# Preparation of a four-layer graph network: records written whole, loads on two queues, two buffers in the column loop

### What is the reference?

```
x += l2norm(segment_sum(h[src] @ Wm + bm, dst) + h @ Ws + bs)            # Wm, Ws from 16 bases
x += segment_sum(h[src] @ W_rel[edge_type], dst)                         # 16 relations
x += (h + A h + A A h + A A A h) / 4,  A[dst, src] = edge_weight         # 3 hops
x += segment_sum(relu(mlp(h[src], h[dst], edge_attr_8)) * (h @ Wsrc)[src], dst) + h @ Wtgt
```

### What was edited?

- `rec1f` (13 x 385 words per partition: source rows, targets, types, base number) and `rec2f` (13 x 513 words) lie in SBUF as they do in DRAM. In `rec_d` the base number moves ahead of the attributes, so its first 385 words are one piece. Each array is written by one transfer. The five and four field transfers and the two 4 B transfers are gone.
- Because the fields of a record lie next to each other, `dst`, `etype` and `eweight` are loaded in pieces of 128 words instead of 1664; `src` still goes to a whole row (`src_raw`).
- Each array has its own padding fill and its own count of `zero_ok`. SP loads `dst` and `src`. ACT's queue loads `etype`, `x`, `eweight`, then writes `start_d`, waits for it, loads `startB`, and only then comes to its first square root.
- DVE works out `start` before the positions; the one-hot counts come right after, PE's counting and index steps move ahead of the projection, and the copy of the tile indices (L1126 to L1128) behind the first two `tiles_of`.
- The first projection leaves through `stage0` (in `ev`), not through `TO`, which now holds `rec2f`.
- In the column loop `eo`, `fld16` and `blki` have two buffers, with semaphores `stair_o[h]` and `attr_o[h]`, so a turn waits for the turn before last. ACT waits for `rec2_out` ahead of the loop, DVE too.
- POOL no longer waits for `attr_s`; SP waits for it after `blkR` is issued, ACT before the second projection.

```diff
-            for dstb, a in ((dstI, dst), (srcI, src), (wI, eweight.bitcast(I32)), (tyI, etype)):
-                sp.dma_start(dstb[0:FULL, :], a[0:FULL * STEPS].rearrange("(p j) -> p j", j=STEPS)).then_inc(s_["edges_in"], 16)
...
+        def load_edges(eng, view, a, semaphore):
+            eng.dma_start(view[0:FULL], a[0:FULL * STEPS].rearrange("(p c j) -> p c j", c=NC, j=P)).then_inc(semaphore, 16)
...
+            load_edges(sp, rec1i[:, :, P:2 * P], dst, s_["edges_in"])
+            sp.wait_ge(s_["zero_ok"], 2)
+            load_edges(sp, src_raw, src, s_["edges_in"])
...
-            for f, b in enumerate((srcI, dstI, tyI)):
-                sp.dma_start(rec_d.rearrange("(p c) j -> p c j", c=NC)[:, :, f * P:(f + 1) * P],
-                             b.rearrange("p (c j) -> p c j", j=P)).then_inc(s_["rec_out"], 16)
...
+            sp.wait_ge(s_["tiles_ok"], 1)
+            sp.wait_ge(s_["types_in"], 48)
+            sp.dma_start(rec_d.rearrange("(p c) j -> p c j", c=NC)[:, :, 0:RW1], rec1i).then_inc(s_["rec_out"], 16)
+            sp.wait_ge(s_["weights_in"], 48)
+            sp.dma_start(rec2_d.rearrange("(p c) j -> p c j", c=NC), rec2f).then_inc(s_["rec2_out"], 16)
...
-                sp.dma_start(attr_s[bass.ds(c * (P // G), P // G), :, :, :].rearrange("g q (t a) e -> (g q t) (a e)", t=2), eo).then_inc(s_["attr_out"], 16)
+                sp.dma_start(attr_s[bass.ds(c * (P // G), P // G), :, :, :].rearrange("g q (t a) e -> (g q t) (a e)", t=2), eo[h]).then_inc(attr_o[h], 16)
...
-            pool.wait_ge(s_["attr_out"], 16 * NC)
-            pool.wait_ge(s_["rec2_out"], 16 * 5)
+            pool.wait_ge(s_["rec2_out"], 16)
             matrix_rows(0, 0)
...
+            act.wait_ge(s_["zero_ok"], 3)
+            load_edges(act, rec1i[:, :, 2 * P:3 * P], etype, s_["types_in"])
+            act.wait_ge(s_["zero_ok"], 5)
+            act.dma_start(Xv[:, 0:NFULL, :], x[0:NFULL * P, :].rearrange("(b p) f -> p b f", p=P)).then_inc(s_["x_in"], 16)
+            act.dma_start(Xv[0:NREST, NFULL, :], x[NFULL * P:N, :]).then_inc(s_["x_in"], 16)
+            load_edges(act, rec2f[:, :, 3 * P:4 * P], eweight, s_["weights_in"])
+            act.wait_ge(s_["tiles_ok"], 1)
+            act.dma_start(start_d.rearrange("(p c) -> p c", c=NC), start[:]).then_inc(s_["start_out"], 16)
+            act.wait_ge(s_["start_out"], 16)
+            act.dma_start(startB, start_d.rearrange("(u s) -> u s", u=1).to_broadcast([P, STEPS])).then_inc(s_["start_in"], 16)
             std(0, LN_SPLIT)
...
-                wait(act, s_["attr_out"], c * 16)
-                act.copy(eo.rearrange("p (a e) -> p a e", a=EA),
+                act.wait_ge(attr_o[h], c * 8 + (16 - 8 * h))
+                act.copy(eo[h].rearrange("p (a e) -> p a e", a=EA),
...
-            dve.memset(X[:], 0.0)
-            dve.memset(dstI, PAD_DST)
+            dve.memset(rec1i[:, :, P:2 * P], PAD_DST).then_inc(s_["zero_ok"], 1)
...
-                wait(dve, s_["stair_out"], c * 32)
+                dve.wait_ge(stair_o[h], c * 16 + (32 - 16 * h))
```

More of the change, by code:

```diff
@@ L47, in gnn_kernel @@
     LN_SPLIT = 3 * BG
-    RW = (3 + EA) * P + 1
+    RW1 = 3 * P + 1
+    RW = RW1 + EA * P
     EDGE = 2
@@ L221, in gnn_kernel @@
         blkf = sb("blkf", [P, 1])
[L222 to L225, removed]
+        blki = sb("blki", [P, 2], I32)
+        eo = (TO[:, 0:EA * P], TO[:, EA * P:2 * EA * P])
+        fld = TO[:, 2 * EA * P:2 * EA * P + 3 * P]
+        fld16 = [TO[:, 2 * EA * P + 3 * P + h * P // 2:2 * EA * P + 3 * P + (h + 1) * P // 2].bitcast(I16) for h in range(2)]
+        stage0 = ev[:].rearrange("p u f -> p (u f)")[:, 0:BG * D]
+        zeros = recb[:].rearrange("p h j -> p (h j)").bitcast(I32)
         ps = [ctx.enter_context(nc.psum_tensor(f"ps{i}", [P, 512], F32)) for i in range(8)]
@@ L257, in gnn_kernel @@
         stair_g = [sem(f"stair_g{h}") for h in range(2)]
+        stair_o = [sem(f"stair_o{h}") for h in range(2)]
+        attr_o = [sem(f"attr_o{h}") for h in range(2)]
         block = ctx.enter_context(nc.Block())
@@ L700, in _ @@
             std(0, LN_SPLIT)
+            for h in range(2):
+                act.wait_ge(attr_o[h], 16 * (NC // 2 + 2 - h))
             turn(1, 4)
@@ L776, in _ @@
             pe.matmul(ps[7][:, 0:2], lower[:], tot[:], start=True, stop=True).then_inc(s_["base_mm"], 1)
+            pe.wait_ge(s_["beg_oh"], 1)
+            for c in range(NC):
+                ins = pe.matmul(ps[7][0:KP, P:2 * P], ohH[:, c, :], ohL[:, c, :], start=c == 0, stop=c == NC - 1)
+            ins.then_inc(s_["beg_ps"], 1)
             pe.wait_ge(s_["mlp_in"], 16 * 20)
@@ L790, in _ @@
             pe.matmul(ps[3][0:EA, D:2 * D], Ae[:], W1t[:, 2 * D:3 * D], start=True, stop=True).then_inc(s_["mlp_mm"], 1)
+            pe.wait_ge(s_["off_in"], 1)
+            pe.matmul(ps[6][0:KP, 0:1], lower[0:KP, 0:KP], begs[:, 0, P - 1:P], start=True, stop=True).then_inc(s_["off_ps"], 1)
+            pe.wait_ge(s_["tile_in"], 1)
+            pe.transpose(ps[5][:, 0:KP], begs[:, 1, :], ident[0:KP, 0:KP]).then_inc(s_["tile_ps"], 1)
             def project(n, w, width, k):
@@ L873, in _ @@
             pe.wait_ge(s_["proj_mv"], NJ * BG)
[L875 to L882, removed]
             pe.wait_ge(s_["tix_ok"], 2)
@@ L1019, in _ @@
             dve.memset(zeroP[:], 0.0)
-            chain(dve.memset(H[:], 1.0))
-            dve.sem_inc(s_["zero_ok"], 1)
+            dve.memset(H[:].rearrange("p (b f) -> p b f", f=DA)[:, :, D:DA], 1.0).then_inc(s_["zero_ok"], 1)
             dve.wait_ge(s_["pool_const"], 8)
@@ L1029, in _ @@
             dve.sem_inc(s_["const_ok"], 1)
[L1031 to L1039, removed]
-            chain(dve.tensor_scalar(srcI, srcI, P - 1, None, ALU.bitwise_and))
-            chain(dve.scalar_tensor_tensor(srcI, srcI, float(NB), hi, ALU.mult, ALU.add))
-            dve.sem_inc(s_["src_rows"], 1)
-            dv = dstI.rearrange("p (c j) -> p c j", j=P)
+            pv, cv, dstv, srcv = rec2f[:, :, 0:P], rec2f[:, :, P:2 * P], rec2f[:, :, 2 * P:3 * P], rec1i[:, :, 0:P]
+            dv, df = rec1i[:, :, P:2 * P], dstv
+            dve.wait_ge(s_["edges_in"], 16 * 6)
+            chain(dve.tensor_copy(dstv, dv))
             dve.tensor_scalar(edgeB[:, 0, :], dv[:, :, 0], 7, None, ALU.logical_shift_right)
@@ L1059, in _ @@
                 chain(dve.tensor_tensor(start2[:, c:c + 1], start2[:, c - 1:c], cnt2[:, c - 1:c], ALU.add))
-            dve.tensor_tensor(q2[:], df[:, :, 0], start2[:], ALU.subtract)
-            chain(dve.tensor_tensor(q[:], blo[:], start[:], ALU.subtract))
-            dve.sem_inc(s_["pc_ok"], 1)
-            dve.sem_inc(s_["tiles_ok"], 1)
+            dve.tensor_tensor(rec2f[:, :, 4 * P], df[:, :, 0], start2[:], ALU.subtract)
+            dve.tensor_tensor(rec1f[:, :, 3 * P], blo[:], start[:], ALU.subtract)
+            chain(dve.tensor_scalar(pv, src_raw, 1.0 / KC, 0.5 / KC - 0.5, ALU.mult, ALU.add))
+            chain(dve.tensor_scalar(pv, pv, 12582912.0, None, ALU.add))
+            chain(dve.tensor_scalar(pv, pv, 12582912.0, None, ALU.subtract))
+            dve.scalar_tensor_tensor(cv, pv, -float(KC), src_raw, ALU.mult, ALU.add)
+            hi = TMP[:, 0:STEPS].bitcast(I32).rearrange("p (c j) -> p c j", j=P)
+            dve.tensor_scalar(hi, src_raw, 7, None, ALU.logical_shift_right)
+            chain(dve.tensor_scalar(srcv, src_raw, P - 1, None, ALU.bitwise_and))
+            chain(dve.scalar_tensor_tensor(srcv, srcv, float(NB), hi, ALU.mult, ALU.add))
+            dve.sem_inc(s_["tiles_ok"], 1)
+            chain(dve.tensor_copy(s2i[:, 1, :], start2[:]))
+            dve.tensor_scalar(s2i[:, 0, :], s2i[:, 1, :], 7, None, ALU.logical_shift_right)
+            chain(dve.tensor_scalar(s2i[:, 1, :], s2i[:, 1, :], P - 1, None, ALU.bitwise_and))
+            chain(dve.tensor_copy(s2f[:], s2i[:]))
+            for half, oh, w in ((0, ohH, KP), (1, ohL, P)):
+                ins = dve.tensor_tensor(oh, s2f[:, half, :].rearrange("p (c u) -> p c u", u=1).to_broadcast([P, NC, w]),
+                                        iotaN[:, 0:w].rearrange("p (u n) -> p u n", u=1).to_broadcast([P, NC, w]), ALU.is_equal)
+            ins.then_inc(s_["beg_oh"], 1)
             parts = [0]
@@ L1086, in _ @@
             layernorm(0, LN_SPLIT)
+            dve.wait_ge(s_["beg_ps"], 1)
+            dve.tensor_tensor_scan(begs[:, 0, :], ps[7][0:KP, P:2 * P], zeroP[:], 0.0, ALU.add, ALU.add).then_inc(s_["off_in"], 1)
             dve.wait_ge(s_["w_in"], 16 * 5)
@@ L1095, in _ @@
             layernorm(LN_SPLIT, NB)
[L1097 to L1104 removed]
+            dve.wait_ge(s_["off_ps"], 1)
+            chain(dve.tensor_copy(offs[:], ps[6][0:KP, 0:1]))
+            dve.tensor_scalar(begs[:, 1, :], begs[:, 0, :], offs[:, 0:1], -1.0, ALU.add, ALU.add).then_inc(s_["tile_in"], 1)
             dve.wait_ge(s_["start_in"], 16)
@@ L1161, in _ @@
             tiles_of(1, 1)
+            dve.wait_ge(s_["tile_ps"], 1)
+            chain(dve.tensor_copy(tcolAll[:], ps[5][:, 0:KP]))
```

(3 more changed lines are left out.)

111 lines of the change are left out of this document (43 added, 68 removed).

### What does the profiler show before the change?

How to read it: one execution, slowest core, us unless ns; L and a number is a source line. 1 busy time by engine, 2 the same in 40 slices (tenths; PEclk the granted TensorE clock), 3 DMA queues, 4 the chain that set the end, 5 groups by cost and what they waited for, 6 DMA issues and landing times.

```text
span 8539.8 us, 133569 instructions
## 1 busy us (share of the span) xinstructions
PE 5791.4 (68%) x42197; PEld 4230.6 (50%) x42197; DVE 4682.3 (55%) x10280; ACT 1529.0 (18%) x4329; POOL 4978.0 (58%) x5265
## 2 busy tenths in 40 slices
PE   2177777777768555555554477777777777787777
PEld 1166666666653555545554222222235555555555
DVE  3388898898981676666674200000015555555555
ACT  1111111111112111111110000000013333333333
POOL 0277777777751777777777510111107777777776
PEclk9565565555565666666665599999976666666666
DMA  5555555555543444444443499999963333333332
GB/s 100 94 92 90 89 93 90 91 91 90 92 88 126 68 70 68 71 68 71 67 72 49 134 426 427 397 426 397 426 254 83 83 81 82 82 82 82 81 82 68
DMA packets 803401, 1178.96 MB, mean 138 GB/s; under 512 B 623063, under 2 KB 656279, under 8 KB 775466
## 3 DMA queue, kind: packets, MB, share of 16 engines
q1 hardware_dynamic: 630458, 923.60, 35.7%
q0 software_dynamic: 172528, 250.20, 15.9%
HBM read 921.76 MB, written 258.23 MB: 138 GB/s over the span
## 4 chain that ended last, share of the span: by engine, by line
POOL 49%; issue 20%; DMA 16%; PE 11%; DVE 2%; SPq 1%; ACT 0%; POOLq 0%; DVEq 0%; ACTq 0%
POOL arena L493 48%; DMA arena<-B_d 12%; PE ps L913 5%; DMA arena<-tab,idx 2%; PE ps L816 2%; PE ps L858 1%; DMA attr_s<-arena 1%; PE ps L809 1%; POOL recb L502 1%; PE ps L845 1%; DMA emb_d<-pair 0%; PE ps L940 0%; SPq L371 0%; PE ps L975 0%; PE ps L798 0%
## 5 line engine op out<-in xcount | busy, mean ns | idle before, releaser
L493 POOL DMA_INDIRECT arena<-tab,idx x4992 | 4730.1, 948 | 1888.8 <-issue 1650.3
L858 PE MATMUL ps<-arena 128*128 128x64 f32 x6656 | 1347.7, 387 | 1100.0 <-DMA arena<-tab,idx 1038.3
L858 PEld LDWEIGHTS ps<-arena 128*128 128x128 f32 x6656 | 1283.5, 296 | 1185.7 <-issue 926.7
L845 PE MATMUL ps<-arena 128*64 128x98 f32 x15872 | 1370.1, 350 | 436.6 <-DVE arena L1217 430.3
L845 PEld LDWEIGHTS ps<-arena 128*64 128x64 f32 x15872 | 1155.8, 207 | 598.3 <-DVE arena L1217 549.2
L913 PE MATMUL ps<-arena,ev 128*64 128x512 f32 (+1 forms) x4836 | 1110.0, 605 | 370.5 <-DMA arena<-B_d 293.7
L1215 DVE TENSOR_TENSOR arena<-arena,ps 128x784 f32<-128x784 f32 x992 | 957.3, 965 | 0.0
L913 PEld LDWEIGHTS ps<-arena,ev 128*64 128x64 f32 x4836 | 382.6, 143 | 1097.7 <-issue 750.9
L531 POOL DMA_INDIRECT ev<-emb_d,dvI x186 | 175.3, 943 | 1260.2 <-PE ps L913 1045.2
L1176 DVE TENSOR_TENSOR arena<-relT,ps 128x1024 f32<-128x1024 f32 x624 | 759.4, 1217 | 198.4 <-issue 195.5
L1282 DVE COPY pair<-ps 128x512 f32<-128x512 f32 x9 | 5.7, 685 | 1440.4 <-PE ps L913 1440.4
(11 more groups left out here) (211 smaller groups left out, 3891.7 us busy)
## 6 DMA issues: line engine op xcount, KB each, us to landing
arena<-B_d SPq DMA_DIRECT2D x186, 3136.0 KB, 17.1
B_d<-stg SPq DMA_DIRECT2D x248, 784.0 KB
arena<-tab,idx POOLq DMA_INDIRECT x4992
arena<-rel_d SPq DMA_DIRECT2D x208, 256.0 KB
tab<-arena SPq DMA_DIRECT2D x26, 1024.0 KB, 3.8
attr_s<-arena SPq DMA_DIRECT2D x13, 512.0 KB, 9.8
stg<-attr_s SPq DMA_DIRECT2D x208, 32.0 KB
rec_d<-arena SPq DMA_DIRECT2D x6, 832.0 KB, 27.4
```

The source lines that it names most:

```text
L493: pool.indirect_dma_start(gat[:, r, k * width:(k + 1) * width], None, table, bass.IndirectOffsetOnAxis(ap=idx[:, r, k:k + 1], axis=0)).the ...
L845: ins = pe.matmul(ps[3 + j % 2][a * KP:(a + 1) * KP, i2 * KC:(i2 + 1) * KC], Lw[:, j % 2, t, :], Rc[:, j % 2, t, :], start=True, stop=True)
L858: ins = pe.matmul(ps[6 + r % 2][:, k * D:(k + 1) * D], S[:, r % 2, k, :], gat[:, r, k * D:(k + 1) * D], start=True, stop=True)
```

### What were the times without the change?

| | us |
|---|---|
| median of 3 runs | 8540.25 |
| lowest and highest | 8535.11, 8542.65 |
| the profiled execution, its own time | 8541.52 |
| its span | 8539.8 |
| its first message gather (L493) starts at | 373.14 |

### Faster or slower?

New time over old: 0.9897, so faster.

The changed kernel takes 8451.89 us (median of 4 runs, 8445.04 to 8458.25) against 8541.45 us for the kernel before (8535.11 to 8543.74 in 4 runs): ratio 0.9897, 95% interval 0.9881 to 0.9912. The forecast was 8453. Its profiled execution took 8453.61 us, with a span of 8451.6.

The account below looks back on a forecast made before the run. Message passes go at POOL's pace, so the change is worth what it takes off the transfer-bound 373.14 us before the first message gather. Gains 52 + 23 + 13 = 88 us, from 8541.52 to 8453 us; range 8430 to 8490.

Parts of the forecast that it names:

- POOL's pace passes the saving on: Message passes: they go at POOL's pace, so time saved before the first message gather moves all later work earlier.
- Part 1: Up to the column loop: queued transfers sum to 128 us, first `tab0` lands at 133, turn 0 at 164; gain 52 us.
- A 512 B load: Edge loads ahead of the loop: `dst`, `etype` or `eweight` in 512 B pieces takes 17 us each (11.3 to 23.6).
- The upper end of the sum: Transfers ahead of the first `tab0` write: at most 176 us, so that write lands at 182 at the latest.
- I cost it at nothing, the record writes being its cover: ACT's wait for `start_d` before its first square root, about 100 us at worst: no cost; up to 30 us without cover.
- The second queue gives only order: Loads ahead of the loop: ACT's loads use the same three DMA engines, so a second queue adds no rate.
- The other case: Loads ahead of the loop: `etype` and `eweight` leave the three engines, first `tab0` at 99, gain 86 us; chance 0.12.
- Part 2: Column loop: second buffers remove only the engines' wait; turns go from 11.4 to 9.5 us, gain 23 us.
- The 10.0 and the 8.4: Column loop: us per turn if each `blk_d` must wait for the last to go, and if two turns pass together.
- The rival in which the loop runs at 5 us: Column loop: runs at the engines' pace because two turns share `blk_d` as latency; gain 77 us, total 8399; chance 0.15.
- Part 3: Behind the loop: POOL needs `rec2_d` alone, so 3.1 us remain of 16.5 before the first message gather; gain 13.4 us.
- Slower through the 512 B pieces: Loads ahead of the loop: slower than before if a piece costs 73 ns; 8557 us at 90 ns; chance 0.04.

Follow-up runs that it names:

- e9: The changed kernel with the loads of `etype`, `x` and `eweight` put back on SP's queue behind `src`: 8437.67 us, ratio 0.9888.
- e4: The changed kernel with the load of `eweight` issued by POOL instead of ACT: 8431.79 us, ratio 0.9878.
- e2: The changed kernel with `blk_d` written once after the column loop in 512 B pieces, not each turn in 4 B pieces: 8396.57 us, ratio 0.9836.
- e3: The changed kernel with each turn's 4 B write doubled, the same 128 numbers also going to a second DRAM array: 8514.50 us.
- e8: The changed kernel with POOL again waiting for all `attr_s` writes before the first record of the dense matrix: 8458.45 us.

### Why was the prediction right, point by point?

- **POOL's pace passes the saving on: right.** In the twelve kernels of the experiments the first gather is 8160 to 8171 us ahead of the end of the span, wherever it begins (182.9 to 345.6).
- **Part 1, the sum of transfers: near in its total, partly by luck, and not what set turn 0.** It gave 133 us for the first table write; with ACT free (e9) it is 129.5 and 130.9 for the first two. The loads were some 10 us cheaper than their terms and the small weights 8 us dearer (5 forecast, 12.8 measured), because what they cost is SP's time to issue them and not their bytes. A 512 B load was taken too dear: `dst` and `src` are in at 29.6 in e9, against 4.7 + 17 + 11.3 = 33 by the terms of the sum. In the changed kernel the projection waited for ACT, until the first table write went out at 133.5. (The upper end of the sum adds to 178, not 176; the 182 behind it is right.)
- **The step that failed: "I cost it at nothing, the record writes being its cover".** ACT's first square root was reckoned at about 100 us at worst and came at 106.5. e9 puts the price of that at 8.5 us at turn 0 and e4 at 16.3; "up to 30" was the bound given. I had looked at where `start_d` lies in the queue, not at ACT having to issue a load into a full queue: 82.8 us of two instructions, with all of ACT's work behind them. What hid it in the total: with ACT free turn 0 comes at 158.5, 5 us before the 164 of the forecast, ACT's wait adds 8.5, and the 2.9 us that are left look like a hit.
- **The second queue gives only order: right,** and that order was a loss (e9). The other case, that ACT's loads go to other engines, falls.
- **Part 2, 9.5 us a turn: right, and the mechanism too, but not its terms.** `blk_d` holds what is behind it (e2, e3), and the buffers take away the engines' wait alone. The 10.0 and the 8.4 were put together from landings; what the runs show is 4.45 us of everything else and 5.1 for the write. The middle was a choice between the two and no finding, and 9.53 against 9.5 is luck: kernels with this loop lie between 8.5 and 9.5. The rival in which the loop runs at 5 us was right about the pace of the engines (4.45) and wrong about what gives it.
- **Part 3, 13.4 us: right,** 17.1 us from the last `attr_s` issue to the first gather before (356.03 to 373.14), 4.0 after; 12.2 by e8. DVE waited for `blkR` until 295.45 us, as forecast, and what comes behind the first gather did not get longer (8164.2 us against 8166.7).
- **Slower through the 512 B pieces: fell.** The first load is issued at 2.7 us and its bytes begin to move at 4.4; with 11.3 us for `src`, a load in such pieces costs by estimate 13.9 us (29.6 - 4.4 - 11.3), 26 ns a piece, far from 73. (The 8557 us that this rival gives at 90 ns does not come out of its own terms: 226 is 28 us past 198, which makes 8569.)

Open: why writes to neighbouring words hold the engines, and for how many bytes of distance. Only 4 and 512 B were tried, the second in one run. How much of the loads a queue takes before issuing blocks was not measured either. Whether `etype` and `eweight` in whole rows would be quicker was not tried either.

### What carries over to other kernels?

When several transfers of a queue land late together, look for the smallest one ahead of them before adding buffers: here one write of 512 bytes in neighbouring 4 B pieces cost 5.1 us a turn, and taking it out of the loop gave as much as the whole rewrite. Look at the number of rows of a load as well as at its bytes; with 120 + 3 rows `dst` and `src` were in at 15.7 us, with 123 at 39.7 (29.6 on one queue). And a transfer issued into a full queue stops its engine (ACT for 46.5 us here): keep long loads off an engine whose arithmetic others wait for.

### What was not expected of the hardware?

- 128 writes of 4 B at neighbouring addresses take 8.8 us to land in the kernel before (9.0 in its last turn, where no gather is under way), and hold another queue's gathers too (landing after 15.6 us with them, 5.1 without); the same at 512 B distance land in 2.5 us.
- Issuing one 6 KB load took 46.5 us of ACT's time (L279), with the queue full.
- PE's granted clock stood at 1.00 (2.4 GHz) in the projection before and at 0.50 (1.2 GHz) in the projection after. It had fallen earlier: between 61 and 101 us, with 5.4 us of PE work in 40, its mean was 0.63. A turn of eight products took 1.71 us in both chains, so no cost of it shows here.
